# Combinations with a ring of 14 row blocks, and an output projection with five

### Which function is being tuned?

```python
# x: (8, 2048, 1024)
x = x + 0.5 * ffn(layernorm(x), gate_w, expert_bias, w_up, w_down)
x = x + attention(layernorm(x), W_qkv, W_out, hyp_k)
x = x + 0.5 * ffn(layernorm(x), gate_w, expert_bias, w_up, w_down)

def ffn(x, ...):                       # 8 experts, the best 2 of each row
    out = sum over the row's 2 experts e of
          weight_e * (gelu(x @ w_up[e].T) @ w_down[e].T)
    return layernorm(out) + x
def attention(x, ...):                 # 16 heads of 64, causal, hyperbolic distance
    q, k, v = split(x @ W_qkv.T)
    ...
    return out @ W_out.T
```

### What does the change do?

Both combinations take their residual rows from a ring of 14 blocks, six of which are loaded when the last step but one of the down product is done, and eight at its end. The first product moves from VectorE to ScalarE, and the sums have three buffers instead of two. V's weights are loaded in 8 pieces of 1024 columns during the first combination and cast by GpSimd, between and after its gathers; VectorE's 16 casts go. The output projection has five buffers, its store is issued two blocks behind instead of three, and the waits for its stores move into the second pass of the experts. The code below is from the program of SyncE, VectorE, ScalarE and GpSimd in turn.

```diff
+    XR = [SBA(f"xr{i}", [128, 1024], F32, offset=87168 + 4096 * i) for i in range(14)]
+    OB = POOL[:3] + [SBA(f"ob{i}", [128, 1024], F32, offset=70784 + 4096 * (i - 3))
+                     for i in (3, 4)]
...
         def combine(c):
+            def row_block(j):
+                load(XR[j % 14][:, :], (x_d if c == 0 else xB_d)[j * 128:(j + 1) * 128, :],
+                     S[f"cxl{j % 14}"])
+            def v_weights(m):
+                if m >= 4:
+                    e.wait_ge(S["wv_cast"], m - 3)
+                load(POOL[m % 4][:, :], wqkvT_r[:, m, 2 * C:3 * C], S[f"wvld{m % 4}"])
+            e.wait_ge(S["dn_mm"], (c + 1) * NU * NT - NT)
+            for j in range(6):
+                row_block(j)
             e.wait_ge(S["dn_mm"], (c + 1) * NU * NT)
-            for j in range(NJ + 3):
-                if j >= 3:
-                    e.wait_ge(S["cb_xa"], jj - 2)
-                    e.dma_start(out=(xA_d if c == 0 else y_d)[(j - 3) * 128:(j - 2) * 128, :],
-                                in_=POOL[(j - 3) % 3][:, :]).then_inc(S[f"cb_st{(j - 3) % 3}"], 16)
-                if j < NJ:
-                    if j >= 3:
-                        n = (j - 3) // 3 + 1 + (0 if c == 0 else blocks_of(j % 3))
-                        e.wait_ge(S[f"cb_st{j % 3}"], 16 * n)
-                        if c == 0:
-                            e.wait_ge(S["ln_out"], 16 + j - 2)
-                    load(POOL[j % 3][:, :],
-                         (x_d if c == 0 else xB_d)[j * 128:(j + 1) * 128, :], S[f"cxl{j % 3}"])
+            for j in range(6, 14):
+                row_block(j)
+            for i in range(4):
+                e.wait_ge(S[f"yst{i}"], 16 * yst_of(i, c))
+            if c == 0:
+                for m in range(4):
+                    v_weights(m)
+            for j in range(NJ):
+                e.wait_ge(S["cb_xa"], c * 16 + j + 1)
+                e.dma_start(out=(xA_d if c == 0 else y_d)[j * 128:(j + 1) * 128, :],
+                            in_=XR[j % 14][:, :]).then_inc(S[f"cb_st{min(j, 2)}"], 16)
+                if j >= 8 and j % 2 == 0 and c == 0:
+                    v_weights(j // 2)
+                if 2 <= j < 4:
+                    e.wait_ge(S[f"cb_st{j - 2}"], 16 * (c + 1))
+                    if c == 0:
+                        e.wait_ge(S["ln_out"], 16 + j - 1)
+                    row_block(j + 12)
...
-        for i in range(16):
-            m, G = i // 2, i % 2
-            if i >= 2:
-                e.wait_ge(S["wv_cast"], i - 1)
-            load(POOL[i % 2][:, 0:512],
-                 wqkvT_r[:, m, 2 * C + G * 512: 2 * C + (G + 1) * 512], S[f"wvld{i % 2}"])
+        e.wait_ge(S["wv_cast"], 8)
...
-        for j in range(NJ + 3):
-            if j >= 3:
-                e.wait_ge(S["op_xb"], 2 * (j - 2))
...
+        e.wait_ge(S["rope_q"], NR)
+        e.wait_ge(S["at_E"], NBAT)
+        for j in range(NJ + 2):
+            if j >= 2:
+                e.wait_ge(S["op_xb"], 2 * (j - 1))
+                e.dma_start(out=xB_d[(j - 2) * 128:(j - 1) * 128, :],
+                            in_=OB[(j - 2) % 5][:, :]).then_inc(S[f"opst{(j - 2) % 5}"], 16)
             if j < NJ:
-                if j >= 3:
-                    e.wait_ge(S[f"opst{j % 3}"], 16 * (j // 3))
-                    e.wait_ge(S["ln_out"], 32 + j - 2)
-                load(POOL[j % 3][:, :], xA_d[j * 128:(j + 1) * 128, :], S[f"opl{j % 3}"])
+                if j >= 5:
+                    e.wait_ge(S[f"opst{j % 5}"], 16 * (j // 5))
+                    e.wait_ge(S["ln_out"], 32 + j - 4)
+                load(OB[j % 5][:, :], xA_d[j * 128:(j + 1) * 128, :], S[f"opl{j % 5}"])
...
             def mixed(j):
-                if jj >= 2:
-                    e.wait_ge(S["cb_xa"], jj - 1)
-                step(e.tensor_scalar_mul(out=CO[j % 2][:, :], in0=CG[j % 3][0][:, :],
-                                         scalar1=W12[:, j:j + 1]))
-                step(e.scalar_tensor_tensor(out=CO[j % 2][:, :], in0=CG[j % 3][1][:, :],
-                                            scalar=W12[:, 16 + j:17 + j], in1=CO[j % 2][:, :],
+                e.wait_ge(S["cb_m"], jj + 1)
+                step(e.scalar_tensor_tensor(out=CO[j % 3][:, :], in0=CG[j % 3][1][:, :],
+                                            scalar=W12[:, 16 + j:17 + j], in1=CO[j % 3][:, :],
                                             op0=ALU.mult, op1=ALU.add))
...
-        for i in range(16):
-            m, G = i // 2, i % 2
-            e.wait_ge(S[f"wvld{i % 2}"], 16 * (i // 2 + 1))
-            e.tensor_copy(out=WVBF[:, m * 1024 + G * 512: m * 1024 + (G + 1) * 512],
-                          in_=POOL[i % 2][:, 0:512]).then_inc(S["wv_cast"], 1)
...
-            for j in range(NJ + 1):
+            def first_copy(j):
+                jj = c * 16 + j
+                e.wait_ge(S[f"cg{j % 3}"], 32 * (c * blocks_of(j % 3) + j // 3 + 1))
+                if jj >= 3:
+                    e.wait_ge(S["cb_xa"], jj - 2)
+                act(CO[j % 3][:, :], CG[j % 3][0][:, :], AF.Identity,
+                    scale=W12[:, j:j + 1]).then_inc(S["cb_m"], 1)
+            for j in range(NJ + 2):
                 if j < NJ:
-                    scales(j)
-                if c == 0 and j:
+                    first_copy(j)
+                if 1 <= j <= NJ:
+                    scales(j - 1)
+                if c == 0 and j >= 2:
...
+        def v_cast(m):
+            e.wait_ge(S[f"wvld{m % 4}"], 16 * (m // 4 + 1))
+            e.tensor_copy(out=WVBF[:, m * 1024:(m + 1) * 1024],
+                          in_=POOL[m % 4][:, :]).then_inc(S["wv_cast"], 1)
         def gather(c):
...
+                if c == 0 and j % 2 and j < 8:
+                    v_cast(j // 2)
+            if c == 0:
+                for m in range(4, NM):
+                    v_cast(m)
```

More of the change, by code:

```diff
@@ L39 @@
     "hl0", "hl1", "hl2", "dn_mm", "dn_ev", "yst0", "yst1", "yst2", "yst3",
-    "cg0", "cg1", "cg2", "o_mv", "o_rs", "cb_t", "cb_xa", "cb_st0", "cb_st1", "cb_st2",
-    "cxl0", "cxl1", "cxl2",
-    "wvld0", "wvld1", "wv_cast", "ones", "v_mm", "v_ev",
[3 rows of a table added]
     "qkld0", "qkld1", "qk_cast", "qk_mm", "rope_rr", "sq_own", "rope_sq", "rope_mm", "rope_q",
@@ L46 @@
     "at_E", "at_M", "at_av", "at_ev", "rs0", "rs1", "at_rc", "rd0", "rd1", "rb0", "rb1", "at_ot",
-    "wold0", "wold1", "wo_cast", "opl0", "opl1", "opl2", "op_mm", "op_xb",
-    "opst0", "opst1", "opst2",
+    "wold0", "wold1", "wo_cast", "opl0", "opl1", "opl2", "opl3", "opl4", "op_mm", "op_xb",
+    "opst0", "opst1", "opst2", "opst3", "opst4",
 )
@@ L161, in build_nc @@
     ZT = SBA("zt", [128, 1024], BF16, offset=178176)
-    CO = [SBA(f"co{i}", [128, 1024], F32, offset=147456 + 4096 * i) for i in range(2)]
-    CG = [[SBA(f"cg{i}_{k}", [128, 1024], BF16, offset=155648 + 4096 * i + 2048 * k)
+    XR = [SBA(f"xr{i}", [128, 1024], F32, offset=87168 + 4096 * i) for i in range(14)]
+    CO = [SBA(f"co{i}", [128, 1024], F32, offset=144512 + 4096 * i) for i in range(3)]
+    CG = [[SBA(f"cg{i}_{k}", [128, 1024], BF16, offset=156800 + 4096 * i + 2048 * k)
            for k in range(2)] for i in range(3)]
-    LNB = [SBA(f"lnb{i}", [128, 1024], BF16, offset=167936 + 2048 * i) for i in range(2)]
+    LNB = [SBA(f"lnb{i}", [128, 1024], BF16, offset=169088 + 2048 * i) for i in range(2)]
+    OB = POOL[:3] + [SBA(f"ob{i}", [128, 1024], F32, offset=70784 + 4096 * (i - 3))
+                     for i in (3, 4)]
     GT = [SBA(f"gt{i}", [128, 128], F32, offset=172032 + 512 * i) for i in range(12)]
@@ L276, in experts @@
                 piece(f, 0, k)
+            if f == 1:
+                for i in range(5):
+                    e.wait_ge(S[f"opst{i}"], 16 * len(range(i, NJ, 5)))
             e.wait_ge(S["scat"], 512 * (f + 1))
@@ L311, in combine @@
         def combine(c):
-            e.wait_ge(S["dn_mm"], (c + 1) * NU * NT)
-            for j in range(NJ + 3):
-                jj = c * 16 + j
-                if j >= 3:
-                    e.wait_ge(S["cb_xa"], jj - 2)
-                    e.dma_start(out=(xA_d if c == 0 else y_d)[(j - 3) * 128:(j - 2) * 128, :],
-                                in_=POOL[(j - 3) % 3][:, :]).then_inc(S[f"cb_st{(j - 3) % 3}"], 16)
-                if j < NJ:
-                    if j >= 3:
-                        n = (j - 3) // 3 + 1 + (0 if c == 0 else blocks_of(j % 3))
-                        e.wait_ge(S[f"cb_st{j % 3}"], 16 * n)
-                        if c == 0:
-                            e.wait_ge(S["ln_out"], 16 + j - 2)
-                    load(POOL[j % 3][:, :],
-                         (x_d if c == 0 else xB_d)[j * 128:(j + 1) * 128, :], S[f"cxl{j % 3}"])
+            def row_block(j):
[8 more added lines that the diff above has]
+                row_block(j)
+            e.wait_ge(S["dn_mm"], (c + 1) * NU * NT)
+            for j in range(6, 14):
[16 more added lines that the diff above has]
+                    row_block(j + 12)
```

(72 more changed lines are left out.)

### What does the profiler show before the change?

The page is one execution under the profiler, slowest core; times in us unless marked ns, Lnnn a source line. Parts: engine busy times, 40 slices in busy tenths (PEclk is TensorE's granted clock), DMA queues, the critical chain, the costliest instruction groups (busy, mean ns, idle before and its releaser), DMA issues.

```text
span 5584.1 us, 88974 instructions; the slowest of 8 cores (5538.7 to 5584.1 us)
## 1 busy us (share of the span) xinstructions
PE 3661.6 (66%) x21624; PEld 2038.0 (36%) x21624; DVE 3055.7 (55%) x4310; ACT 2651.6 (47%) x2465; POOL 411.1 (7%) x529
## 2 busy tenths in 40 slices
PE   1699999877786164434444433353899999887881
PEld 1566666533332032212212110022566666433330
DVE  4233333465556837878878777753233333565666
ACT  2222222233332428999999999951222222333332
POOL 2000000000000241101111100002000000000002
PEclk9899999999998595555555555576999999999995
DMA  8666676799897521101101000036566666899997
GB/s 248 193 217 205 208 215 202 247 307 304 293 308 261 158 53 24 24 17 25 27 13 29 16 14 23 18 97 227 193 217 206 202 219 202 303 318 315 310 311 217
DMA packets 383042, 975.49 MB, mean 175 GB/s; under 512 B 124660, under 2 KB 157428, under 8 KB 317076
## 3 DMA queue, kind: packets, MB, share of 16 engines
q1 hardware_dynamic: 286532, 815.00, 47.0%
q10 hardware_dynamic: 73552, 112.49, 5.6%
q0 software_dynamic: 22528, 42.29, 2.5%
HBM read 806.27 MB, written 163.05 MB: 174 GB/s over the span
## 4 chain that ended last, share of the span: by engine, by line
PE 42%; DMA 19%; issue 14%; ACT 13%; DVE 10%; POOL 1%; SPq 1%; DVEq 0%; ACTq 0%; POOLq 0%
PE pp L503 35%; DMA ht<-h 9%; ACT tb L1066 6%; ACT zb L1066 6%; PE pp L518 4%; DMA ys<-yo 3%; DVE zb L992 3%; DMA y<-pool 1%; DMA xrow<-xs 1%; DMA xB<-pool 1%; PE pp L586 1%; DVE zb L977 1%; DMA pool<-x 1%; DVE yac L847 1%; SPq L263 1%
## 5 line engine op out<-in xcount | busy, mean ns | idle before, releaser
L503 PE MATMUL pp<-wu,xT 128*128 x9984 | 1389.2, 270 | 101.8 <-issue 38.7
L503 PE MATMUL pp<-wq,ht 128*128 x4992 | 1149.0, 386 | 263.8 <-DMA ht<-h 132.0
L503 PEld LDWEIGHTS pp<-wu,xT 128*128 128x128 bf16 x9984 | 956.4, 96 | 515.7 <-issue 315.5
L1066 ACT ACTIVATE gel<-pp 128x512 bf16<-128x512 f32 (+1 forms) x640 | 375.0, 586 | 1305.3 <-PE pp L503 1173.9
L832 DVE COPY hst<-pp 128x512 bf16<-128x512 bf16 (+1 forms) x640 | 265.7, 417 | 1167.9 <-PE pp L518 802.6
L1066 ACT ACTIVATE wq<-stg 128x2048 bf16<-128x2048 f32 x240 | 457.6, 1910 | 870.4 <-DMA stg<-wdn 693.4
L847 DVE TENSOR_TENSOR yac<-pp,yac 128x512 f32<-128x512 f32 x936 | 646.3, 692 | 386.6 <-PE pp L503 288.8
L503 PEld LDWEIGHTS pp<-wq,ht 128*128 128x128 bf16 x4992 | 492.1, 99 | 920.0 <-issue 505.5
L657 PE MATMUL pp<-eb,vp 128*65 128x512 bf16 (+3 forms) x640 | 236.2, 516 | 507.0 <-ACT eb L1066 273.0
L1066 ACT ACTIVATE zb<-zb 128x2048 f32<-128x2048 f32 (+1 forms) x320 | 524.1, 1638 | 0.8 <-DVE zb L992 0.7
L992 DVE SCALAR_TENSOR_TENSOR zb<-tb,consts,zb 128x2048 f32<-128x2048 f32 (+1 forms) x160 | 324.7, 2029 | 207.1 <-ACT tb L1066 206.1
(11 more groups left out here) (137 smaller groups left out, 2695.2 us busy)
## 6 DMA issues: line engine op xcount, KB each, us to landing
stg<-wup SPq DMA_DIRECT2D x256, 1024.0 KB
stg<-wdn SPq DMA_DIRECT2D x256, 1024.0 KB
ht<-h SPq DMA_DIRECT2D x288, 512.0 KB, 9.0
h<-hst ACTq DMA_DIRECT2D x288, 256.0 KB, 5.6
xrow<-xs SPq DMA_DIRECT2D x78, 256.0 KB, 3.6
ys<-yo ACTq DMA_DIRECT2D x156, 128.0 KB, 4.3
pool<-x SPq DMA_DIRECT2D x32, 512.0 KB, 8.8
ht<-h SPq DMA_DIRECT2D x32, 384.0 KB, 5.0
```

Of the source, the lines that this page charges most:

```text
L503: i = e.matmul(out, stationary[k], w_tiles[k][..., bass.ds(col, 256)], start=(k == 0), stop=(k == n - 1))
L1066: return e.activation(out=dst, in_=src, func=func, **kw)
```

### What were the times without the change?

| stretch of the span, us | what runs | length | TensorE busy | VectorE busy | ScalarE busy | DMA share | GB/s | granted clock |
|---|---|---|---|---|---|---|---|---|
| 1820 to 1860 | first combination, its middle | 40 | 5.06 | 35.66 | 21.25 | 0.67 | 198 | 0.50 |
| 1940 to 1968 | V's weights | 28 | 1.06 | 7.52 | 0.00 | 0.55 | 157 | 0.50 |
| 1968 to 2025 | V's projection | 57 | 57.00 | 2.78 | 24.38 | 0.33 | 53 | 0.97 |
| 3703 to 3799 | output projection | 96 | 71.09 | 57.57 | 32.51 | 0.58 | 186 | 0.91 |
| 5500 to 5584 | second combination, most of it | 84 | 0.00 | 60.64 | 27.30 | 0.75 | 225 | 0.50 |

### Did it help?

The kernel now needs 0.69% less time.

The changed kernel takes 5527.86 us in the median of 19 runs (5517.32 to 5563.65); the kernel before takes 5573.83 us in the median of 19 (5560.55 to 5607.08). The ratio is 0.9931, 95% interval 0.9916 to 0.9947: some 38 us off a kernel of 5574 us, a small gain that is clear of the noise. The profiled execution took 5552.89 us, and its slowest core is core 2 with a span of 5551.3 us.

The account below looks back on a forecast made before the run. Three stretches between the large matrix products, each bounded differently: 35 us net around the first combination, 16 in the output projection, 14 in the second combination, sum 65, of which 61 kept for unseen contention; 5536 us, range 5512 to 5564.

Parts of the forecast that it names:

- contention of the row blocks with what runs before the combination: Ahead of both combinations: some 4 us at the first's start, loads crowding the second's, 4 us kept for unseen contention.
- The gathers: Start of both combinations: row blocks and weights share DMA engines with first gathers; some 4 us in the first with first copy.
- The first product on ScalarE: First combination: VectorE sets the pace, so moving the product to ScalarE gives about 0.85 us a block, 14 us in all.
- V's weights: After the first combination: loading and casting them alone fills 1940.1 to 1967.9 us; done during the combination, 28 us go.
- The memsets: Before V's eviction: GpSimd begins these 14.5 us of work after its casts and the eviction waits, costing some 3 us.
- The output projection: Store then load costs 5.5 us a block on three blocks; with five blocks TensorE sets the pace, about 80 us: 16 off.
- The second combination: Store to store about 7.1 us; with rows ahead, VectorE's 4.7 us a block bounds it; 14 us taken off.
- The rival: Both combinations: ScalarE waits in order for each gather, 9 us a block, costing 16 and 43 us against 28 and 16; 5612 us.

### Why was the prediction right in direction and its gain too large?

- **What the time did, and the main cause.** The kernel became 0.7% faster (5573.83 to 5527.86 us in the median) because the combinations' work and V's weights left the path: 26.4 us from loading and casting V's weights during the first combination, 23.6 us from the first to the sixteenth sum of the first combination, 22.5 us inside the second (8.7 + 87.2 + 13.4 to 7.1 + 69.3 + 10.4), 8.2 us in the output projection. Against that stand 33.6 us lost just ahead of the two combinations, where the early loads of the residual rows slow the stores of the experts' results. The prediction had 5536 us and 61 us of gain; the ratio gives 38. That 5536 lies within 10 us of the measured time is in part luck: it started from 5596.94 us, the median of three runs, where nineteen have 5573.83, and 61 us less than that would be 5513. It gave the larger chance, 0.55, to a gain of over 1%, and 0.41 to a change within 1%, which came.
- **The step that failed: contention of the row blocks with what runs before the combination.** It was priced at about 4 us at the start of the first combination (with the first product's new place in it), 3 us in the second, where the last stores of the experts' results were named beside the first gathers, and 4 us kept for what could not be seen. It is 17.8 and 15.8 us, from the start of the down product's last step to the first gather (43.6 to 61.4, 44.2 to 60.0). The residual rows, 14 blocks of 512 KB, were moved ahead of the gathers, but what runs there is no idle time of the DMA engines: each tile's result is stored in 128 KB, four buffers deep, and a store that took 3.3 us in the median and at most 5.8 took 4.1, and up to 12.5 (core 2). VectorE waits for the buffer, TensorE for VectorE. With all row blocks loaded after the last store, and GpSimd's first casts moved behind later gathers, both stretches were back at 43.9 and 44.5 us; with six of the fourteen early they were 51.9 and 51.7. The Trainium skill, in "DMA: Bandwidth & Descriptors", section "Queues, rings and completion order", says that each DMA engine takes turns between the queues that have work for it, packet by packet. That agrees with stores being slowed and not stopped, as the shortest took 1.8 us after 1.7. No run here tells it from a limit elsewhere on the way to HBM.
- **The gathers, which the prediction feared for, suffered less.** It saw the loads crowd the first gathers. The first weighted sum came 2.4 us later behind its first gather in the first combination and 1.6 us earlier in the second. What crowded the first was V's weights: with them loaded later it came after 6.4 us, sooner than the 8.6 us of the kernel before, although the row blocks stayed early.
- **The first product on ScalarE.** Predicted 0.85 us a block, 14 us. With the product alone put back on VectorE the stretch from the first to the sixteenth sum grew by 11.8 us in the first combination and by 9.4 in the second. The mechanism was right, the pace 7.13 us instead of 7.99.
- **V's weights.** Predicted 28 us, measured 26.4; and sharing the time cost 6.7 us of that, 4.6 at the first sum (11.0 against 6.4 with the weights loaded later) and 2.1 in the sums (105.7 against 103.6); 4 us had been set aside for the start. The 2.1 can be seen in VectorE's own instructions: beside GpSimd's casts the weighted sums took 2.0 us longer in all (core 2), and with the casts away none of them did.
- **The memsets were taken for a cost alone.** The prediction charged 3 us for their delay of V's eviction, and V's projection did take 2.6 us more. It passed over what they did in the kernel before, though that kernel's records show it: one product of 0.74 us took 14.50 us beside memsets of 14.46 us. With only the memsets moved out of the first combination, it fell from 129.3 to 115.5 us from first to sixteenth sum, so of the 23.6 us gained there 13.8 are theirs and 11.8 the product's, less 2.1 for the casts of V's weights (13.8 + 11.8 - 2.1 = 23.5; the three were measured in different kernels, so the sum is an estimate). It leaves nothing for the ring: VectorE, busy 35.66 of 40 us, had set the pace there already. The Trainium skill, in "SBUF — State Buffer", section "Who interferes with whom", says that a `tensor_scalar` of VectorE can use the port pair that it shares with GpSimd, and that whoever issues first holds it while the other stands still. The trace agrees: the memsets began 0.5 us before the product, which waited for all eight.
- **The output projection.** Predicted 16 us, from 96 to 80, because TensorE, busy 71 of 96 us, would set the pace; measured 8.2 (93.9 to 85.7). The stores are off the chain as foreseen, but TensorE does not run through: it waits for the normalised rows that it is to transpose, 16.7 us in nine waits on core 2, and two blocks take 9.55 us. On that core the steady pace, 4.8 us a block, is even under the 5.0 of the forecast; the first four blocks took 23.6 us instead of 20. The idle time of an engine was read as caused by one wait, and the next one was behind it. This is read from the trace; no run changed it alone.
- **The second combination.** Predicted 5471 to 5567 us, 96 from the first gather to the end where core 0 had 113, so 17 us less before contention; measured 86.8 (7.1 + 69.3 + 10.4) from 109.3 in the mean, 22.5 less, and 6.7 with the 15.8 lost ahead of it, where 14 were forecast. VectorE's 4.7 us a block was right (4.5 in most steps). The 7.1 us from store to store was one interval and not the pace: the sums of the kernel before came 6.1 us apart in the mean on that core. Of the 17.9 us between the first and the sixteenth sum, 9.4 are the product's and 8.5 the ring's and the third sum buffer's together.
- **The rival** had ScalarE stand still for each gather, at 9 us a block. That did not come about: the pace was 7.1 and 4.5 us. Its price of 43 us for the second combination doesn't follow from the two paces it names either: 9 against 7.1 us is 30 us for sixteen blocks.

What stays open: what the whole kernel gains with the row blocks after the stores. The stretches around the combinations show 27 us (17.5 + 15.5 ahead of the gathers, + 0.3 - 0.5 within the first combination, - 3.9 - 2.3 within the second), and the ratio is 0.988 with an interval of 0.983 to 0.993, which still reaches the changed kernel's 0.992 to 0.995; the down product's own spread is of that size.

### What carries over to other kernels?

Before loads are moved into an earlier stage, look at what that stage has in flight: a short store through a few buffers that an engine waits for can be slowed by bulk loads in another queue, and each round of the buffers pays for it again (VectorE waited 14 times in one step here, 30.7 us in all, where it had waited 11 times, 14.3 us). Here 7 MB of early loads cost 16 us ahead of the second combination and brought its first sum 3.9 us nearer; issued after the last store, the same ring nearly kept the pace (71.6 us against 69.3, where three buffers had 87.2 with the product still on VectorE). When two engines work beside each other, look for the one instruction of a group whose duration is far above the median: the mean of a line hides it, the maximum shows it. And an in-order queue of an engine carries every wait on to what stands behind it, as here, with all row blocks late, a cast that waited 25.0 us for its weights did to the gathers.

### What did the runs show of the hardware that was not expected?

- A `tensor_scalar` of VectorE, 128x1024 from bf16 to float32, took 14.50 us instead of 0.74 beside eight memsets of GpSimd of 14.46 us in all; with the memsets elsewhere its longest was 0.75 us, on every core.
- VectorE's sum of two tensors, 1.28 us, took 2.61 us where it began beside two casts of GpSimd (2.02 us):

```profile
1917.57 2.02 POOL L1270 CAST wvbf<-pool 128x1024 bf16<-128x1024 f32 x2
...
1918.08 2.61 DVE L874 SCALAR_TENSOR_TENSOR co<-cg,w,co 128x1024 f32<-128x1024 bf16 x1
```

The Trainium skill, in "SBUF — State Buffer", section "Who interferes with whom", says that an instruction of VectorE with two inputs in SBUF contends with one of GpSimd that reads SBUF. This row agrees, and so does the run without these casts, where no sum took over 1.29 us on any core.

- Stores of 128 KB that land in 1.7 to 5.8 us took up to 12.5 us beside loads of 512 KB each in another queue, while the DMA engines moved 262 GB/s in the mean (core 2, 1775 to 1812 us).
